# Attention stage of a transformer block: the work ahead of the units in a new order, transfers issued by two engines, some conversions moved

**Trace summary.** The page is one execution under the profiler, slowest core; times in us unless marked ns, Lnnn a source line. Parts: engine busy times, 40 slices in busy tenths (PEclk is TensorE's granted clock), DMA queues, the critical chain, the costliest instruction groups (busy, mean ns, idle before and its releaser), DMA issues.

```text
span 1013.9 us, 15719 instructions
## 1 busy us (share of the span) xinstructions
PE 976.6 (96%) x5655; PEld 751.0 (74%) x5655; DVE 707.3 (70%) x1391; ACT 428.2 (42%) x759; POOL 684.6 (68%) x499
## 2 busy tenths in 40 slices
PE   6989999999999999988999999999999999999997
PEld 5766666766777676754777888888888888888886
DVE  6466777877696778877778677776755877777722
ACT  4356555555115455555425333332533434333232
POOL 5037777899535999988167876644787668766273
PEclk9999999999999999998999999999999999999999
DMA  5523322233421333231223211112334312211053
GB/s 197 166 63 85 79 75 74 75 80 84 126 82 38 95 84 91 74 95 43 83 95 125 94 63 63 63 63 89 119 114 125 104 63 83 84 63 63 21 156 135
DMA packets 49181, 90.69 MB, mean 89 GB/s; under 512 B 10448, under 2 KB 10960, under 8 KB 48848
## 3 DMA queue, kind: packets, MB, share of 16 engines
q1 hardware_dynamic: 48560, 89.43, 29.6%
q10 hardware_dynamic: 544, 0.26, 0.1%
HBM read 55.84 MB, written 8.39 MB: 63 GB/s over the span
## 4 chain that ended last, share of the span: by engine, by line
PE 76%; DVE 9%; POOL 7%; ACT 3%; issue 2%; DMA 2%; SPq 0%; ACTq 0%; POOLq 0%; DVEq 0%
PE ps L1760 19%; PE ps L1761 19%; PE ps L1762 19%; PE ps L1858 6%; PE ps L1892 5%; PE ps L1832 5%; POOL p_sum L777 3%; PE ps L1906 2%; PE ps L1866 1%; DVE attn L1434 1%; DVE stats L1553 1%; POOL p_sum L780 1%; DVE stats L1558 1%; DVE xt_lo L1369 1%; DVE ps L1392 1%
## 5 line engine op out<-in xcount | busy, mean ns | idle before, releaser
L1392 DVE CUSTOM_DVE_ANT_0 ps<-ps,mask_q 128x384 f32<-128x384 f32 (+7 forms) x256 | 190.1, 779 | 65.6 <-PE ps L1832 63.4
L1858 PE MATMUL ps<-q_stack,k_stack 98*128 98x512 f32 (+3 forms) x384 | 118.5, 385 | 8.2 <-DMA q_stack<-x_in 5.5
L1832 PE MATMUL ps<-k_stack,q_stack 96*128 96x512 f32 (+3 forms) x384 | 107.0, 360 | 2.2 <-DVE st_lo L1375 0.9
L799 POOL TENSOR_TENSOR dn_lo<-dn_raw,dn_hi 128x512 fp32r<-128x512 f32 x48 | 66.3, 1382 | 42.8 <-ACT dn_hi L1152 42.8
L1858 PEld LDWEIGHTS ps<-q_stack,k_stack 98*128 98x128 f32 x384 | 63.1, 193 | 34.8 <-DMA q_stack<-x_in 7.5
L1832 PEld LDWEIGHTS ps<-k_stack,q_stack 96*128 96x128 f32 x384 | 66.5, 191 | 27.5 <-DVE m_full L1392 10.9
L844 POOL TENSOR_TENSOR gu_lo<-s_raw,gu_hi 128x1024 fp32r<-128x1024 f32 x27 | 64.8, 2402 | 23.2 <-ACT gu_hi L1224 23.2
L1030 ACT ACTIVATE p_own<-ps 128x512 f32<-128x512 f32 x112 | 61.0, 598 | 38.2 <-PE ps L1858 20.5
L1247 ACT ACTIVATE silu<-ps 128x512 f32<-128x512 f32 x27 | 16.2, 599 | 141.5 <-DVE ps L1651 141.5
L1030 ACT ACTIVATE x_in<-ps 128x512 f32<-128x512 f32 x112 | 61.1, 598 | 30.9 <-PE ps L1858 20.3
L840 POOL TENSOR_TENSOR a_lo<-gu_raw,a_hi 128x512 fp32r<-128x512 f32 x27 | 35.8, 1327 | 50.9 <-ACT a_hi L1217 50.7
(11 more groups left out here) (237 smaller groups left out, 2783.9 us busy)
## 6 DMA issues: line engine op xcount, KB each, us to landing
gu_raw<-gu_w SPq DMA_DIRECT2D x37, 512.0 KB, 3.6
dn_raw<-dn_w SPq DMA_DIRECT2D x48, 256.0 KB, 2.7
q_stack<-st_hi SPq DMA_DIRECT2D x128, 64.0 KB, 2.0
k_stack<-st_hi SPq DMA_DIRECT2D x128, 64.0 KB, 2.0
x_in<-x SPq DMA_DIRECT2D x24, 256.0 KB, 4.7
qk_raw<-qk_w SPq DMA_DIRECT2D x16, 256.0 KB, 3.1
q_stack<-st_lo SPq DMA_DIRECT2D x64, 64.0 KB, 2.0
k_stack<-st_lo SPq DMA_DIRECT2D x64, 64.0 KB, 2.0
```

The lines of the kernel that those rows point to most:

```text
L799: nc.gpsimd.tensor_tensor(dn_lo[:, s], dn_raw[:, s], dn_hi[:, s].bitcast(F32), ALU.subtract).then_inc(dn_split, 1)
L1392: nc.vector.tensor_tensor_reduce(out=scores, in0=scores, in1=mask_q[:, SEQ - (t + 1) * P:], scale=1.0, scalar=MASKED, op0=ALU.add, op1=ALU ...
L1832: last = nc.tensor.matmul(bank[:, 0:width], q_stack[0:QK_ROWS, s, h, t * P:(t + 1) * P], k_stack[0:QK_ROWS, s, h, half * CH:half * CH + wi ...
L1858: last = nc.tensor.matmul(bank[:, at_col:at_col + n * P], k_stack[0:ROWS, s, h, kt * P:(kt + 1) * P], q_stack[0:ROWS, s, h, t * P:(t + n) ...
```

**Timings so far.**

| | before |
|---|---|
| median of 3 runs | 1013.17 us (1012.03 to 1013.72) |
| profiled execution | 1015.81 us, span 1013.9 us |
| TensorE (PE) busy | 976.6 us, 96% |
| VectorE (DVE) | 707.3 us, 70% |
| ScalarE (ACT) | 428.2 us, 42% |
| GpSimd (POOL) | 684.6 us, 68% |
| chain of waits | PE 76%, DVE 9%, POOL 7%, ACT 3%, issue 2%, DMA 2% |

**Task.**

```python
def _L0_attn_ref(hidden_states, q_w, k_w, v_w, o_w, q_b, k_b, v_b, o_b):   # 16 heads of 32, s = 1024
    q, k, v = proj(q_w, q_b), proj(k_w, k_b), proj(v_w, v_b)               # x @ w.T + bias, by heads
    scores = jnp.einsum('bhqd,bhkd->bhqk', q, k) * scale
    scores = jnp.where(ki > qi, -jnp.inf, scores)                          # causal
    attn = jax.nn.softmax(scores, axis=-1)
    out = jnp.einsum('bhqk,bhkd->bhqd', attn, v)
    return out.transpose(0, 2, 1, 3).reshape(b, s, 512) @ o_w.T + o_b

def _L0_ffn_ref(h, w_gate_up, w_down):                                     # 512 -> 2 x 2048 -> 512
    gate, up = jnp.split(jnp.einsum('bsh,oh->bso', h, w_gate_up), 2, axis=-1)
    return jnp.einsum('bsi,hi->bsh', jax.nn.silu(gate) * up, w_down)

x = x + _layernorm(_L0_attn_ref(_layernorm(x), ...))                       # x: 2 x 1024 x 512, fp32
x = x + _layernorm(_L0_ffn_ref(_layernorm(x), ...))
```

**Modification.**

- `START` has a new order. The wide maxima (M 8 to M 15, two banks each) are spread between projections and values; three quarters of unit 2's first projection ("N") move from the head of unit 0 into it; the values of tile 7 move from it into unit 0, behind the transposed maxima. V 5, 6 and 7 take two banks of the ring.
- Dummy products ahead of tiles 4 to 7 are gone (those ahead of tiles 1 to 3 stay).
- For unit 0, SyncE issues the transfers into `k_stack` and ScalarE those into `q_stack`, each high part as soon as it is there; before, SyncE issued all of them after the low part. All loads of the second batch's tiles are issued ahead of them.
- ScalarE's conversions of the weights of unit 1 come later, its work on the second batch's tiles is divided around the projections of unit 1.
- In units 1 to 4 the transposes of the second batch's tiles come after one more projection product, and their conversion on ScalarE after the exponentials of round 3 instead of round 2.
- In units 6 and 7 ScalarE makes the high part of a slice of the attention output, and GpSimd only the low part; before, GpSimd made both.

```diff
--- before.py
+++ after.py
 BUSY = 2 * P
-BUSY_AT_TILE = {**{_t: 7 for _t in range(1, TT)}, TT + 15: 3}
+BUSY_AT_TILE = {1: 7, 2: 7, 3: 7, TT + 15: 3}
 HALF = P * TT // SETS
...
 BANKS_MAX = sum(m[2] for m in MAXES)
+BANKS_OF_LAST = MAXES[-1][2]
 NEEDS_REST = TT
...
 LAG_X = 3
-START = [("X", 0), ("X", 1), ("X", 2), ("X", 3), ("V", 0), ("X", 4), ("P", (0, 0)), ("X", 5), ("V", 1), ("X", 6), ("X", 7), ("V", 2),
-         ("P", (0, 1)), ("M", 0), ("M", 1), ("M", 2), ("M", 3), ("V", 3), ("M", 4), ("M", 5), ("M", 6), ("M", 7), ("P", (1, 0)),
-         ("V", 4), ("V", 5), ("M", 8), ("L", 0), ("M", 9), ("V", 6), ("V", 7), ("M", 10), ("L", 1), ("M", 11), ("M", 12), ("L", 2),
-         ("M", 13), ("L", 3), ("M", 14), ("M", 15)]
+START = [("X", 0), ("X", 1), ("X", 2), ("X", 3), ("V", 0), ("X", 4), ("X", 5), ("P", (0, 0)), ("X", 6), ("X", 7), ("V", 1), ("P", (0, 1)),
+         ("V", 2), ("M", 0), ("M", 1), ("P", (1, 0)), ("M", 2), ("M", 3), ("L", 0), ("L", 1), ("M", 8),
+         ("V", 3), ("M", 4), ("M", 9), ("V", 4), ("M", 5), ("M", 10), ("L", 2), ("M", 11), ("L", 3),
+         ("V", 5), ("M", 12), ("M", 6), ("N", 0), ("M", 7), ("M", 13), ("N", 1), ("M", 14), ("N", 2), ("M", 15), ("V", 6)]
+AFTER_MAXIMA, AFTER_ROWS = 6, 7
+WIDE_VALUES = (5, AFTER_MAXIMA, AFTER_ROWS)
...
         return MAXES[arg][2]
-    return 0 if kind == "L" else 1 + arg[0] if kind == "P" else 1
+    if kind == "V":
+        return 1 + (arg in WIDE_VALUES)
+    return 0 if kind in "LN" else 1
...
+def row_uses(g):
+    return NCH + (banks_of("V", AFTER_ROWS) if g == 0 else 0)
 def use_body(g):
...
     for before in range(g):
-        use += NCH + (BANKS_MAX if before + 1 < ALL_UNITS else 0) + SUM_BANKS * has_sums(before) + len(REST_TILES.get(before, ()))
+        use += row_uses(before) + (BANKS_MAX if before + 1 < ALL_UNITS else 0) + SUM_BANKS * has_sums(before) + len(REST_TILES.get(before, ()))
         if before % UNITS == UNITS - 1:
...
     rest = len(REST_TILES.get(g - 1, ())) if n >= REST_AFTER else 0
-    return use_body(g - 1) + NCH + MAX_OFF[n] + (SUM_BANKS * has_sums(g - 1) if n >= EARLY else 0) + rest
+    return use_body(g - 1) + row_uses(g - 1) + MAX_OFF[n] + (SUM_BANKS * has_sums(g - 1) if n >= EARLY else 0) + rest
...
     if kind == "V" and b == 0:
-        return START_AT["V", t]
+        return START_USES + NCH if t == AFTER_ROWS else START_AT["V", t]
     if kind == "V" or b == 0:
...
                 cols = slice(c * CH, (c + 1) * CH)
+                if g == 0:
+                    sp.wait_ge(st_hi_ready, c + 1)
+                    for n in range(2):
+                        for h in range(2):
+                            sp.dma_start(k_stack[n * HD:(n + 1) * HD, s, h, cols].bitcast(F32),
+                                         st_hi[(2 + h) * HD:(3 + h) * HD, c, :].bitcast(F32)).then_inc(k_loaded[s][c], DMA)
+                    sp.wait_ge(bank_free, use_of_p(0, c) + 1)
+                    for h in range(2):
+                        sp.dma_start(k_stack[2 * HD:3 * HD, s, h, cols].bitcast(F32),
+                                     st_lo[(2 + h) * HD:(3 + h) * HD, c, :].bitcast(F32)).then_inc(k_loaded[s][c], DMA)
+                    return
                 for h in range(2):
...
                     sp.dma_start(qk_bias[:, :], qk_w[:, :, KT * P:].rearrange("u p n -> p (u n)"), allow_slow_non_contiguous=True).then_inc(qk_bias_loaded, DMA)
-            for t in range(TT // 2):
+            load_qk(1)
+            for t in range(TT):
                 load_rest(t)
-            load_qk(1)
-            sp.wait_ge(bank_free, use_of_p(0, 0) + 1)
-            load_q(0, 0)
-            load_k(0, 0)
-            for t in range(TT // 2, TT):
-                load_rest(t)
-            sp.wait_ge(bank_free, use_of_p(0, 1) + 1)
-            load_k(0, 1)
-            load_q(0, 1)
+            for c in range(NCH):
+                load_k(0, c)
             load_qk(2)
...
                     if b + 1 < BATCH and u >= UNITS - 2:
-                        pool.wait_ge(late_full, late_of((b + 1) * UNITS - 1, 1))
-                        split_attn(b, u - (UNITS - 2))
+                        k = u - (UNITS - 2)
+                        pool.wait_ge(attn_part_hi, k + 1)
+                        nc.gpsimd.tensor_tensor(xt_lo[:, b, k, :], attn[:, k, :], xt_hi[:, b, k, :].bitcast(F32), ALU.subtract).then_inc(attn_split, 1)
                     if g + 1 == ALL_UNITS:
...
+            def load_first_q(c):
+                cols = slice(c * CH, (c + 1) * CH)
+                act.wait_ge(st_hi_ready, c + 1)
+                for n in (0, 2):
+                    for h in range(2):
+                        act.dma_start(q_stack[n * HD:(n + 1) * HD, 0, h, cols].bitcast(F32),
+                                      st_hi[h * HD:(h + 1) * HD, c, :].bitcast(F32)).then_inc(q_loaded[0][c], DMA)
+                act.wait_ge(bank_free, use_of_p(0, c) + 1)
+                for h in range(2):
+                    act.dma_start(q_stack[HD:2 * HD, 0, h, cols].bitcast(F32),
+                                  st_lo[h * HD:(h + 1) * HD, c, :].bitcast(F32)).then_inc(q_loaded[0][c], DMA)
             def hi_of_vo(n, hi, k):
...
                 return rest_raw[:, 1, t, :].rearrange("p (k c) -> p k c", k=KT)
+            def sum_of_rest(tiles):
+                for t in tiles:
+                    act.wait_ge(rest_loaded[t], DMA)
+                    nc.scalar.activation(rest_tile(t), raw_tile(t), ACT.Copy, accum_out=rest_sum[:, t:t + 1]).then_inc(rest_summed, 1)
+            def squares_of_rest(tiles):
+                for t in tiles:
+                    nc.scalar.activation(rest_tile(t), raw_tile(t), ACT.Square, bias=rest_less[:, t:t + 1], accum_out=rest_square[:, t:t + 1]).then_inc(rest_summed, 1)
...
                     copy_acc(g - 1)
+                if g + 2 in (UNITS, UNITS + 1):
+                    hi_of_part(0, g + 2 - UNITS)
                 if g + 3 < ALL_UNITS:
...
                         hi_of_proj(g + 2, 0)
-                    if r == 2:
+                    if r == 3:
                         for t in REST_TILES.get(g, ()):
...
                         hi_of_vo(0, vw_hi, (e - 2) * KT // 2 + k)
-                elif e == 5:
-                    hi_of_qk(1)
                 while e >= 2 and done < START.index(("M", 0)):
...
                         hi_of_xt(0, t, use_of_xt(t))
+                        if t == TT - 1:
+                            load_first_q(0)
+                            hi_of_qk(1)
                     if START[done][0] == "X":
                         break
-            for t in range(TT):
-                act.wait_ge(rest_loaded[t], DMA)
-                nc.scalar.activation(rest_tile(t), raw_tile(t), ACT.Copy, accum_out=rest_sum[:, t:t + 1]).then_inc(rest_summed, 1)
+            load_first_q(1)
+            sum_of_rest(range(1))
             hi_of_proj(1, 0, use_of_p(1, 0))
+            sum_of_rest(range(1, TT))
             hi_of_qk(2)
...
             act.wait_ge(rest_centre, 1)
-            for t in range(TT):
-                nc.scalar.activation(rest_tile(t), raw_tile(t), ACT.Square, bias=rest_less[:, t:t + 1], accum_out=rest_square[:, t:t + 1]).then_inc(rest_summed, 1)
+            squares_of_rest(range(1))
+            hi_of_proj(1, 1)
+            squares_of_rest(range(1, TT))
             act.wait_ge(rest_summed, 2 * TT)
             nc.scalar.activation(rest_std[:, :], rest_square[:, :], ACT.Sqrt, bias=eps[:, :], scale=1.0 / HID).then_inc(std_ready, 1)
-            hi_of_proj(1, 1)
...
-            def lo_of_proj(g, c, use=None, banks=1):
+            def lo_of_proj(g, c, use=None):
                 vec.wait_ge(st_hi_ready, NCH * g + c + 1)
...
                 nc.vector.scalar_tensor_tensor(st_lo[:, c, :], ps[:, bank], qk_bias[:, g % UNITS:g % UNITS + 1], st_hi[:, c, :].bitcast(F32),
-                                               ALU.add, ALU.subtract).then_inc(free, banks)
+                                               ALU.add, ALU.subtract).then_inc(free, 1)
...
                     vec.wait_ge(p_used, 2 * UNITS * b)
-                nc.vector.tensor_tensor(v[:, t, :], ps[:, use % RING], v_bias[:, :], ALU.add).then_inc(bank_free, 1)
+                nc.vector.tensor_tensor(v[:, t, :], ps[:, use % RING], v_bias[:, :], ALU.add).then_inc(bank_free, 1 if b else banks_of("V", t))
...
                 use = use_of_rows(g)
-                vec.wait_ge(bank_free, use)
+                vec.wait_ge(bank_free, use if g else use_of_max(0, len(MAXES) - 1) + BANKS_OF_LAST)
                 negative = ps[:, use % RING, 0:2 * TT].rearrange("p (h t) -> p h t", h=2)
...
-                vec.wait_ge(attn_part_hi, k + 1)
+                vec.wait_ge(attn_part_hi, (KT - 1) * b + k)
                 nc.vector.tensor_tensor(xt_lo[:, b, k, :], attn[:, k, :], xt_hi[:, b, k, :].bitcast(F32), ALU.subtract).then_inc(attn_split, 1)
...
                 negated(g)
+                if g == 0:
+                    values(0, AFTER_MAXIMA)
```

(36 more changed lines are left out.)

**Forecast.** The prediction took TensorE's in-order queue before unit 0's scores as the bound where the change acts: 1013.2 - 8.5 (that stage) - 1.8 (units 1 to 4) - 0.2 (units 6 and 7) = 1002.7 us; predicted 1003 us, range 999.5 to 1008.5.

**Effect.** New time over old: 0.9899, so faster.

| | before | after |
|---|---|---|
| median | 1013.44 us (1012.03 to 1014.23, 4 runs) | 1004.96 us (1003.62 to 1006.43, 4 runs) |
| ratio | 1 | 0.9899 (95% interval 0.9874 to 0.9925) |
| span of the profiled execution | 1013.9 us | 1004.5 us |

The changed kernel is faster by 8.5 us, about 1%. Set against the rows of before, these rows answer to the earlier trace rows: the timeline of TensorE and of the issuing queues, and the busy times by stretch.

The account below looks back on a forecast made before the run.

Parts of the forecast that it names:

- The stage as a queue of TensorE, 8.5 us: Before unit 0's scores at 71.56 us, TensorE's in-order queue sets the time; idling, dummies and lower clock removed save 8.5 us.
- The terms of that sum, each by itself: Stage before unit 0's scores: dummies 3.1, waits 5.2 and clock 1.7 us add to 10.0 us, less about 1.5 us.
- Two queues so that the first maxima are not late: Unit 0's stack transfers, 0.6 us each to issue: two queues halve the run of twelve; no gain of its own given.
- The granted clock stays up: Stage before unit 0's scores: clock of 0.66 over 5 us costs 1.7 us, should stay up if the wait ahead goes.
- 5.2 us of waits recovered between 36 us and the first scores, less 1.5 us of new ones: From 36 to 69 us, TensorE idling of 2.98 + 0.70 + 1.50 us goes; new ScalarE issue and VectorE value waits cost 1.5.
- Units 1 to 4, 1.8 us: Later tiles and their later conversion free up to 1.6 + 0.9 us of waits; 1.8 us taken.
- Units 6 and 7, 0.2 us: GpSimd loses two casts, ScalarE gains two copies; TensorE hardly waits for either, so 0.2 us.
- All later work simply starts sooner: After the changed parts: savings come off the 1013.2 us total in full, with no term for time lost in later stretches.
- The other side, 1016 us by half clock and late stacks: First stage: half clock for some 20 us costs 10 us, ScalarE's issues delay stacks 3 us; slower by over 0.2%: 0.03.

**Why the prediction was right.**

The forecast was 1003 us, between 999.5 and 1008.5 us; measured were 1004.96 us, 8.5 us below the 1013.44 us of the kernel before. The main cause of the gain is the stage ahead of the units: TensorE reaches the first scores of unit 0 at 62.60 us instead of 71.56 us, 9.0 us sooner, and all later work begins sooner by that. That the time came within 2 us of the forecast is in part luck: in the traces the changed parts gained 11.6 us, where the forecast had 10.5 us, and a stretch that nothing had touched gave back 3.8 us in the profiled execution.

- *The stage as a queue of TensorE, 8.5 us.* Right in kind and size (9.0 us). TensorE's waits ahead of the first scores, those for the tiles of x left out, are 2.3 us where 6.4 us stood, and the stretch of 5 us at a granted clock of 0.66 (1.7 us) is gone. With the 3.1 us of dummy products these make 8.9 us.
- *The terms of that sum, each by itself.* This step was too simple: the forecast added 3.1 us for the dummy products, 5.2 us for waits and 1.7 us for the clock. With the dummy products alone taken out of the kernel before, the first scores came 1.4 us sooner, and the time moved by less than its interval (ratio 0.9997, interval 0.9976 to 1.0018). With the new order alone they came 2.8 us sooner (0.9990, 0.9974 to 1.0006). The whole change with the dummy products put back has them 6.6 us sooner, and taking these out then gives 1.5 to 2.3 us more. With everything but the second queue and the earlier issue that goes with it they came 2.3 us sooner (69.30 us), no better than with the order alone. These two parts give their full gain only with the transfers issued early and by two engines: with one queue the maxima wait 4.5 us for the stacks, and what the dummies leave free turns into waiting. The two queues in the old order were not run; in the trace of before TensorE never waits for a transfer of projected rows into the stacks, so that by themselves they would likely give little, which is not shown. Nor was the second queue parted from the earlier issue.
- *Two queues so that the first maxima are not late.* Right, and undervalued: the forecast gave it no term of its own. With one queue and the late issue again the first scores come 6.7 us later, 4.5 us of it waiting and 1.7 us the clock.
- *The granted clock stays up.* Right: 1.00 from 32 us to the first scores. With the wide maxima put in a row again, the waits grew by only 0.8 us, but the granted clock was 0.51 for seven microseconds, and the first scores came 3.1 us later. The forecast's premise, that the clock stays up if the wait ahead of its fall goes, fits this and is not shown by it: the changed kernel had waits of 0.56, 0.41 and 0.89 us in the same place and kept 1.00. In four of eight traces with this stage the clock fell at about 15 us, ahead of the part that the forecast spoke of.
- *5.2 us of waits recovered between 36 us and the first scores, less 1.5 us of new ones.* The waits left there are 2.3 us, all for VectorE's values and maxima, none for ScalarE's issues: 2.9 us net instead of 3.7 us. A further 0.9 us came from ahead of 36 us, which the forecast had not counted: 1.2 us of waits for vw_lo and xt_lo are gone, and a new one of 0.3 us for a tile has come.
- *Units 1 to 4, 1.8 us.* Measured 1.3 us, and 1.2 us less with the tiles back in their old place. The old waits of 2.5 us went as forecast, but a new one of 3.1 us came: the later conversion holds a bank that a maximum waits for. Taking that wait away in its turn (the last projection product put ahead of it) gave nothing, 95.8 us for the four units either way.
- *Units 6 and 7, 0.2 us.* Too small: 1.2 us, and 1.2 us lost with GpSimd's casts put back. The forecast went by TensorE's named waits, and these were 0.38 and 0.32 us for GpSimd's sums, more than its 0.2 us; the rest isn't named as a wait of TensorE at all. The chain of waits has GpSimd at 7% before, 8% with its casts put back and 2% after; all in all the four traces with the casts on GpSimd have 5 to 8%, the ten without 0 to 4%. With the casts its queue had no gap there, so that most of their 2 x 1.04 us moved the sums, 0.2 us in unit 6 and 1.0 us in unit 7.
- *All later work simply starts sooner.* This did not hold in the profiled execution: of 13.2 us that the last tile of the second batch came sooner (11.6 us by the change, 1.6 us by the clock), 3.8 us were given back in the next 14 us. VectorE's subtraction h_lo took 2.74 us instead of 1.11 us behind a GpSimd operation, TensorE waited 1.83 us for it (2.2 us of the 3.8 us, by the two traces where the long operation came without a fall of the clock), and the clock fell to half for 3.4 us (the rest). In a second trace of the same kernel it didn't happen, the span was 1001.8 us, and the median there was 10.5 us below that of the kernel before on the same chip. It isn't the change's doing: the long operation came in four of fourteen traces, one of them of the kernel before without its dummies, and each time GpSimd had begun 0.02 to 0.06 us ahead of VectorE some four microseconds earlier; in the nine where GpSimd began 0.01 to 0.17 us behind, it didn't come. In the fourteenth GpSimd was ahead by 0.04 us too, but was made to wait with its long operation, and the subtraction took 0.69 us: 475.0 us from the last tile to the end, where the same kernel without this wait took 477.1 us. What sets the lead of a few hundredths is not shown: two copies meant to put VectorE off moved its first cast by only 0.02 us.
- *The other side, 1016 us by half clock and late stacks.* Neither came together: the six transfers of each queue for the first half of the stacks were issued by 28.5 us, and the first maxima, at 31.7 us, didn't wait.

**What to carry to other kernels.**

Read the terms of a stage as a chain, not as a sum: a dummy product or a bad order is worth its duration only while nothing else becomes the last to arrive, so look for what is next in line (here twelve issues of 0.6 us each on one queue) and shorten that first. A queue that is full without a gap sets the time even where the engine that bounds the kernel shows hardly a wait for it (here GpSimd in units 6 and 7: 0.7 us of waits, 1.2 us of time). And compare two kernels stage by stage by common marks: a difference of 9 us in the spans was 13 us of gain and 4 us lost in a stretch that nothing had touched.

**What the runs showed of the hardware.**

- Two engines block each other by who comes first, to a few hundredths of a microsecond. A VectorE subtraction of 128x512 with both inputs in SBUF takes 0.69 us with GpSimd idle, 1.11 us when it begins 0.24 us behind a GpSimd operation of 0.80 us, and 2.74 us when it begins 0.36 us behind one of 2.54 us; in the last two cases it ends 0.55 us after GpSimd's. The other way round, GpSimd's operation of 2.41 us took 2.85 us where it began 0.58 us ahead of the subtraction's end. With one input in PSUM the same subtraction took 0.69 us in the middle of GpSimd's operation. The Trainium skill, in SBUF — State Buffer, "SBUF: two separate sides", says that a VectorE instruction with two SBUF inputs and a GpSimd instruction that reads SBUF share a port pair by an exclusive lock, and that whichever starts first has it for the whole instruction, while the other fully blocks; the traces agree, with the durations above.
- VectorE's cast of h_hi takes 0.43 us ahead of GpSimd's sum of weights and 0.96 to 0.99 us beside one that began 0.02 to 0.06 us sooner. In the four microseconds of alternating operations that follow, GpSimd is then one operation further in its queue, and the subtraction meets the long operation on gu_lo instead of the sum of 0.80 us.
- In the kernel with the wide maxima in a row the granted clock fell behind three waits of 0.25 to 0.69 us within 2.5 us, and was 0.51 for seven microseconds; the changed kernel, with waits of 0.56, 0.41 and 0.89 us between 49 and 59 us, kept 1.00. What decides between the two is not shown. The clock also fell to half for 3.4 us at about 15 us in one trace of the changed kernel and not in the other, and in the second batch's first unit in four of the fourteen traces (0.79 from 312 to 320 us in the trace of before). Such stretches moved what follows by 0.3 to 1.7 us, so they have to be taken out before traces are compared.
- A stack transfer took 0.6 us of the issuing engine's time on SyncE, and 0.6 to 0.9 us on ScalarE. Beside ScalarE's queue, one of SyncE's first four took 1.80 us. The twelve transfers of the first half of the stacks were issued in 7.6 us by one queue and in 5.3 us by two, those of the second half in 4.0 us by two.
